# Adding a per-expert output bias with a matmul in the expert stage instead of with VectorE in the last group

## What was changed

`b2` is no longer added in the last group. With each expert's w2, its row of `b2` is now loaded twice, into partitions 0 and 32 of a part of `scl` that is otherwise zero; VectorE scales the 33 partitions to float16 (partition 32 is then replaced by what rounding left over), and each output tile of the expert stage begins with one more matmul, of 33 rows of ones against these 33 rows. The broadcast loads of `b2`, `b2coef`, `add_b2` (2 x 16 instructions of VectorE) and the wait of silu for them go, and `reg_f` shrinks to `cpair`. Two memsets (the ones, and the zeros of `scl`) are added at the start.

```diff
@@ -117,7 +117,8 @@
         la = reg_c[:, L0:L0 + D]
         lb = reg_c[:, L0 + D:L0 + D + P]
-        assert L0 + D + P <= SLOTS * 3 * PC
+        b2p = reg_c[:, L0 + D + P:L0 + 2 * D + P].bitcast(F16).rearrange("p (s n) -> p s n", s=2)
+        assert L0 + 2 * D + P <= SLOTS * 3 * PC
 
...
@@ -134,9 +135,7 @@
         last_g = reg_c[:, 4 * 3 * PC:4 * 3 * PC + SPC * D].rearrange("p (s d) -> p s d", s=SPC)
         last_x = reg_c[:, 4 * 3 * PC + SPC * D:4 * 3 * PC + 2 * SPC * D].rearrange("p (s d) -> p s d", s=SPC)
-        reg_f = sb("reg_f", [P, KT * D], F32)
-        cpair = reg_f[:, :].bitcast(F16).rearrange("p (h k f) -> p h k f", h=2, k=KT)
-        b2rows = reg_f[:, :].rearrange("p (n d) -> p n d", n=2 * B)
+        cpair = sb("cpair", [P, 2, KT, D], F16)
         stack = sb("stack", [P, NRAW], F16)
...
@@ -151,11 +150,13 @@
         tbias = sb("tbias", [P, 2, NTERM], F32)
         ascl = sb("ascl", [P, KT, 3 * NB], F32)
+        b2r = scl[:, 1:3, :]
 
         ident = sb("ident", [P, P], F32)
         ident3 = sb("ident3", [P, P], F32)
         ident64 = sb("ident64", [P, P], F16)
         ones = sb("ones", [P, P], F32)
+        ones16 = sb("ones16", [P, P], F16)
         share = sb("share", [P, NST, 2], F32)
...
@@ -372,6 +371,9 @@
                 if w == 0:
                     sp.dma_start(b1t[:, slot, :], b1[bass.ds(j, 1), :, :].rearrange("a p k -> p (a k)")).then_inc(b1_in[slot], 16)
+                else:
+                    for row in (0, 32):
+                        sp.dma_start(b2r[row:row + 1, slot, :], b2[bass.ds(j, 1), :]).then_inc(b2_in[slot], 16)
                 sp.dma_start(wstage[:, w, :].rearrange("p (k f) -> p k f", k=KT),
...
@@ -409,10 +412,6 @@
                              source[:, s, :]).then_inc(stored[s], 16)
 
-            sp.wait_ge(x1_ps, 16)
-            for n in range(2 * B):
-                j = sp.value_load(idx[0:1, n:n + 1], min_val=0, max_val=E - 1)
-                sp.dma_start(b2rows[:, n, :], b2[bass.ds(j, 1), :].to_broadcast([P, D])).then_inc(b2_in, 16)
             for s in range(SPC):
...
@@ -607,7 +606,6 @@
                             else:
                                 act.wait_ge(fm_in[s], 16 * c + 16)
-                            act.wait_ge(b2_added, SPC * c + s + 1)
                             gate = (last_g if last else fin_g)[:, s, :]
...
@@ -635,7 +633,9 @@
             vector.memset(epst[:, :], EPS)
             vector.memset(ones[:, :], 1.0)
-            vector.memset(idx[:, :], 0).then_inc(setup_done, 2)
+            vector.memset(ones16[:, :], 1.0).then_inc(setup_done, 1)
+            vector.memset(idx[:, :], 0)
+            vector.memset(b2r, 0.0).then_inc(setup_done, 1)
             vec.sem_inc(hmix_ready, 2)
...
@@ -750,7 +750,6 @@
                     link(vector.scalar_tensor_tensor(coef[:, :, choice, :], rt[:, 4 + choice, :].rearrange("p (b s) -> p b s", b=B),
                                                      1.0 / WS, rt[:, 6, :].rearrange("p (b s) -> p b s", b=B), ALU.mult, ALU.mult))
-                    link(vector.tensor_tensor(b2coef[:, choice, :], rt[:, 4 + choice, :], rt[:, 6, :], ALU.mult))
 
...
@@ -847,6 +846,11 @@
                         if t == 0:
                             w_low(n, 1)
+                            vec.wait_ge(b2_in[slot], 32 * b + 32)
+                            vector.tensor_scalar(b2p[0:33, slot, :], b2r[0:33, slot, :], WS, None, ALU.mult).then_inc(b2_hi, 1)
+                            vec.wait_ge(b2_hi, n + 1)
+                            vector.scalar_tensor_tensor(b2p[32:33, slot, :], b2r[32:33, slot, :], WS, b2p[32:33, slot, :],
+                                                        ALU.mult, ALU.subtract).then_inc(b2_ready, 1)
                         if t == 3:
...
@@ -915,23 +919,6 @@
                 vector.tensor_tensor(hffn[:, r, 1, :], h32[:, r % 2, :], hffn[:, r, 0, :], ALU.subtract).then_inc(h_ready, 1)
 
-            def add_b2(c, batch, tiles, last):
-
-                gate = last_g if last else fin_g
-                for s in tiles:
-                    t = SPC * c + s
-                    if last:
-                        vec.wait_ge(lm_in, 16)
-                    else:
-                        vec.wait_ge(fm_in[s], 16 * c + 16)
-                    vector.scalar_tensor_tensor(gate[:, s, :], b2rows[:, 2 * batch, :], b2coef[:, 0, col(t, 1)], gate[:, s, :],
-                                                ALU.mult, ALU.add).then_inc(b2_half, 1)
-                for s in tiles:
-                    t = SPC * c + s
-                    vec.wait_ge(b2_half, t + 1)
-                    vector.scalar_tensor_tensor(gate[:, s, :], b2rows[:, 2 * batch + 1, :], b2coef[:, 1, col(t, 1)], gate[:, s, :],
-                                                ALU.mult, ALU.add).then_inc(b2_added, 1)
-
             def base(c, s, last):
...
@@ -994,16 +980,9 @@
                 if g == 1:
                     vec.wait_ge(down_read, 4 + SPC * NCH)
-                if g < len(GROUPS) - 1:
-                    with vec.Fori(0, NCH - 1) as c:
-                        body(g, c, False)
-                    body(g, NCH - 1, False)
-            g = len(GROUPS) - 1
-            vec.wait_ge(b2_in, 16 * 2 * B)
-            with vec.Fori(0, NCH // B) as c:
-                body(g, c, False, 0)
-            body(g, NCH - 2, False, 1)
-            body(g, NCH - 1, True, 1)
+                with vec.Fori(0, NCH - 1) as c:
+                    body(g, c, False)
+                body(g, NCH - 1, g == len(GROUPS) - 1)
 
...
@@ -1067,6 +1046,7 @@
                             mm(ps[:, ABA + 1, :], lb[64:64 + R, :], la[64:64 + R, :], start=True, stop=True).then_inc(aba_ps, 1)
                     pe.wait_ge(w_ready[1], n + 2)
+                    pe.wait_ge(b2_ready, n + 1)
                     for s in range(8):
...
@@ -1081,10 +1061,11 @@
 
                         pe.wait_ge(hmix_ready, 8 * n + 4 * c + 6)
+                        mm(ps[:, OUT + s % 2, :], ones16[0:33, :], b2p[0:33, slot, :], start=True, stop=False)
                         tok = slice((s % SPC) * P, (s % SPC + 1) * P)
                         for f in range(KT):
                             last = three(ps[:, OUT + s % 2, :], lambda h: hmix[:, c, h, f, tok],
-                                         lambda h: wpair[:, 1, h, f, :], f == 0, f == KT - 1)
+                                         lambda h: wpair[:, 1, h, f, :], False, f == KT - 1)
                         last.then_inc(out_ps, 1)
...
```

More of the change, by code:

```diff
@@ L178, in build @@
         coef = sb("coef", [P, B, 2, NST // B], F32)
-        b2coef = sb("b2coef", [P, 2, NST], F32)
         rk = sb("rk", [1, 12, B], F32)
@@ L220, in build @@
         b1_in = [sem(f"b1_in{r}") for r in range(2)]
-        b2_in = sem("b2_in")
-        b2_half = sem("b2_half")
-        b2_added = sem("b2_added")
+        b2_in = [sem(f"b2_in{r}") for r in range(2)]
+        b2_hi = sem("b2_hi")
+        b2_ready = sem("b2_ready")
         pre_ps = sem("pre_ps")
@@ L315, in build @@
         FINAL_AT = [{1: (), 2: (0, 1), 3: (2, 3)}, {1: (0, 1, 2), 2: (3,), 3: ()}]
-        BIAS_AT = [{1: (0, 1), 2: (2, 3), 3: ()}, {1: (0, 1, 2, 3), 2: (), 3: ()}]
         VEC_ATTN, SCA_ATTN = [], []
@@ L387, in _ @@
             sp.wait_ge(amerged, 4 * 4 + 4)
+            sp.wait_ge(b2_ready, 2 * B)
             with sp.Fori(0, UNITS) as u:
@@ L954, in output, with body @@
                 vector.tensor_tensor(tokens[:, s, :], gate[:, s, :], tokens[:, s, :], ALU.add).then_inc(fout, 1)
-            def body(g, c, last, batch=None):
+            def body(g, c, last):
                 first, n = GROUPS[g]
@@ L971, in body @@
                     if new is None:
-                        add_b2(c, batch, BIAS_AT[last][v], last)
                         for s in FINAL_AT[last][v]:
```

## What the kernel has to compute

```python
def expert_outputs(h, w1, b1, w2, b2):
    pre = einsum('bsd,edf->ebsf', h, w1) + b1[:, None, None, :]
    act = stack([tanh(pre[0]), gelu(pre[1]), silu(pre[2])])
    return einsum('ebsf,efd->ebsd', act, w2) + b2[:, None, None, :]

def moe(h, ...):
    top_val, top_idx = top_k(softmax(router_logits), 2)
    top_val = top_val / (sum(top_val) + 1e-08)
    for i in range(2):
        j = top_idx[:, 0, i]                       # one expert per batch
        moe_out = moe_out + top_val[..., i:i + 1] * expert_out[j, batch_idx]

xn = layernorm(x)
s  = attention_and_mlp(xn)        # x1 = xn + o(xn);  s = x1 + down(silu(gate(x1)) * up(x1))
g  = silu(moe(xn))
return x + s * g
```

## Baseline

| what | value |
|---|---|
| time, median of 3 runs | 765.2 us (763.8 to 766.44) |
| time of the profiled execution | 765.2 us |
| its span in the trace | 763.5 us |
| mean granted clock of TensorE | 0.971 of full |
| TensorE matmul busy (PE) | 706.1 us, 92%, 3482 instructions |
| VectorE busy (DVE) | 553.6 us, 73%, 931 instructions |
| ScalarE busy (ACT) | 400.9 us, 53%, 649 instructions |
| the chain that ended last | PE 79%, DVE 9%, issue 4%, DMA 4%, ACT 2% |
| TensorE waits of the last 160 us | one, of 4.8 us, for VectorE |

### One profiled run, no edit

How to read it: one execution, slowest core, us unless ns; L and a number is a source line. 1 busy time by engine, 2 the same in 40 slices (tenths; PEclk the granted TensorE clock), 3 DMA queues, 4 the chain that set the end, 5 groups by cost and what they waited for, 6 DMA issues and landing times.

```text
span 763.5 us, 11620 instructions
## 1 busy us (share of the span) xinstructions
PE 706.1 (92%) x3482; PEld 332.1 (43%) x3482; DVE 553.6 (73%) x931; ACT 400.9 (53%) x649; POOL 10.0 (1%) x11
## 2 busy tenths in 40 slices
PE   2149999999999899999999999999999999999994
PEld 2144444444444444554554444444444444444441
DVE  6388859787597888577677686776857765268887
ACT  4168868387874666565766553645536442122211
POOL 4000000000000000000000000000000000000000
PEclk9568999999999999999999999999999999999998
DMA  9753022251205222031112111111111330115411
GB/s 198 129 174 119 29 99 70 73 209 38 85 0 202 74 83 71 12 84 55 55 56 83 53 30 55 55 56 54 30 56 55 90 129 0 56 56 165 163 57 55
DMA packets 33349, 61.34 MB, mean 80 GB/s; under 512 B 5152, under 2 KB 5536, under 8 KB 33248
## 3 DMA queue, kind: packets, MB, share of 16 engines
q1 hardware_dynamic: 32128, 54.95, 23.3%
q0 software_dynamic: 1184, 5.96, 3.2%
HBM read 52.51 MB, written 8.39 MB: 80 GB/s over the span
## 4 chain that ended last, share of the span: by engine, by line
PE 79%; DVE 9%; issue 4%; DMA 4%; ACT 2%; SPq 1%; DVEq 0%; ACTq 0%
PE ps L1015 25%; PE ps L1017 25%; PE ps L1016 25%; DMA reg_b<-in_x 3%; DVE suma L762 2%; PE ps L1114 1%; PE ps L1157 1%; ACT term L476 1%; PE ps L1097 1%; DVE reg_a L677 1%; DMA reg_b<-in_w 1%; DVE bst L656 1%; DVE stack L811 1%; PE ps L1067 1%; PE ps L1068 1%
## 5 line engine op out<-in xcount | busy, mean ns | idle before, releaser
L476 ACT ACTIVATE term<-codes,tbias 128x512 f32<-128x512 int32 x290 | 190.4, 715 | 11.1 <-DMA codes<-in_unit_codes 11.1
L1015 PE MATMUL ps<-reg_b,reg_c 128*128 (+1 forms) x448 | 169.8, 379 | 1.7 <-DVE reg_b L903 1.7
L1016 PE MATMUL ps<-reg_b,reg_c 128*128 (+1 forms) x448 | 169.8, 379 | 0.0
L1017 PE MATMUL ps<-reg_b,reg_c 128*128 (+1 forms) x448 | 169.8, 379 | 0.0
L762 DVE SCALAR_TENSOR_TENSOR suma<-term,suma 128x512 f32<-128x512 f32 x174 | 119.3, 686 | 16.5 <-ACT term L476 14.2
L911 DVE SCALAR_TENSOR_TENSOR reg_d<-ps,reg_d 128x512 f32<-128x512 f32 x56 | 38.6, 689 | 95.3 <-PE ps L1017 88.5
L581 ACT ACTIVATE reg_d<-reg_d 128x512 f16<-128x512 f32 x56 | 35.4, 631 | 114.6 <-DVE reg_d L911 114.6
L1015 PE MATMUL ps<-reg_c,reg_d 128*128 128x512 f16 x224 | 85.6, 382 | 4.8 <-DVE reg_d L916 4.8
L1016 PE MATMUL ps<-reg_c,reg_d 128*128 128x512 f16 x224 | 85.6, 382 | 0.0
L1017 PE MATMUL ps<-reg_c,reg_d 128*128 128x512 f16 x224 | 85.4, 381 | 0.0
L577 ACT ACTIVATE reg_d<-ps 128x512 f32<-128x512 f32 x56 | 33.3, 594 | 75.7 <-PE ps L1017 75.6
(11 more groups left out here) (140 smaller groups left out, 896.1 us busy)
## 6 DMA issues: line engine op xcount, KB each, us to landing
codes<-in_unit_codes SPq DMA_DIRECT2D x42, 256.0 KB, 2.7
scl<-in_unit_scales SPq DMA_DIRECT2D x84, 128.0 KB, 3.0
reg_b<-in_w SPq DMA_DIRECT2D x9, 1024.0 KB, 5.3
codes<-in_attn_codes SPq DMA_DIRECT2D x16, 256.0 KB, 2.7
m_store<-reg_c POOLq DMA_DIRECT2D x2, 2048.0 KB, 9.7
reg_e<-m_store SPq DMA_DIRECT2D x12, 256.0 KB, 4.7
reg_e<-in_x SPq DMA_DIRECT2D x12, 256.0 KB, 5.0
out<-reg_e SPq DMA_DIRECT2D x12, 256.0 KB, 2.5
```

The source lines that it names most:

```text
L476: nc.scalar.activation(term[:, e, :], codes_k, ACT.Relu, bias=tbias[:, ws, e:e + 1], scale=NF4_TERMS[e][0] * (WS if ws else 1.0)).then_inc ...
L1015: mm(dst, stationary(0), moving(0), start=first, stop=False)
L1016: mm(dst, stationary(0), moving(1), start=False, stop=False)
L1017: return mm(dst, stationary(1), moving(0), start=False, stop=last)
```

## Forecast, written ahead of the run

TensorE was taken to bound the kernel in both stages touched. 765.2 + 6.9 (added matmuls) - 5.6 (earlier end) = 766.5 us, plus about half a microsecond for the change of shape: 767.0 us, 8 times in 10 between 763.6 and 770.2.

## Measured

The kernel now needs 0.75% more time.

The changed kernel takes 771.16 us (median of 4 runs, 770.07 to 771.92), the kernel before 765.17 us on the same chip. The ratio is 1.0075 with a 95% interval of 1.0062 to 1.0087. The forecast was 767.0 us with a range of 763.6 to 770.2, so the time lies above the range.

A forecast was written before the change was run, and what follows sets the result against it.

The forecast's parts named there:

- the plain matmuls: Expert stage: one added matmul for each of 32 output tiles, 0.216 us each whatever its rows, 6.9 us in full.
- the end: Last chunk: without eight VectorE bias instructions TensorE's wait and slow clock go, 4.8 + 0.8 = 5.6 us earlier.
- the price of the change of shape: Expert stage, entering the bias matmul's shape: up to 0.09 us more each, up to 3 us; about half a microsecond summed.
- the other 24 bias instructions of VectorE: First three chunks of the last group: removing VectorE's bias work gives nothing, since TensorE doesn't wait there.
- loads, split and memsets: Eight small loads and eight VectorE split instructions fall into slack; two setup memsets run while x loads: no cost.

## Review

### Why the prediction was wrong, and where it was right

**The main cause of the slow-down.** The bias matmul works on 33 rows between neighbours of 128 rows, and TensorE pays some 0.1 us for going into that shape and 0.1 us for coming out of it, 32 times. With the same matmul over 128 rows (95 of them useless for the result) the kernel took 764.8 us instead of 771.16, no different from the kernel before (ratio 1.0005, 0.9988 to 1.0021). Only the row count was changed, in the matmul and in the scaling of its operand, so 6.4 of the 12.2 us that the 32 matmuls cost (771.16 us with them, 758.94 us without) are this toll; it is 6.0 us if each kernel is set against its own runs of the kernel before, 765.17 and 764.76 us. The rest, 5.8 us, is the plain matmuls. Against these 12.2 us stand 6.2 us that the end of the kernel gained.

**Wrong: the price of the change of shape.** The forecast had a row that showed a step of 0.31 us where 0.22 was the rule, into a 48-row matmul. It named "up to 0.09 us more" and up to 3 us in all, and then put half a microsecond into the sum. Measured for 33 rows: into the shape 0.31 us, out of it 0.31 to 0.32 us, together 0.20 us more per tile, 32 x 0.2 = 6.4 us. Two errors lie in that one term. The observed 0.09 us was treated as a risk instead of a price, and only the way in was counted. (The rows did not show the way out by itself: that matmul is a float32 one, and float32 ones over 16 rows follow it.) With 0.09 us for either side, 32 x 0.18 = 5.8 us, the same sum would have come to 772.3 us. The term was mis-sized by 5.9 us, which is the whole miss (771.2 - 767.0 = 4.2 us) and more; the plain matmuls (1.1 us below their forecast) and the end (0.6 us above its gain) gave 1.7 us back. The 1.1 us isn't clear of the scatter of the two medians behind it.

What decides is not that the row count differs from the neighbours' but that it is at most half of the array: 65 rows gave steps of 0.22 us and 764.99 us, 64 rows steps of 0.31 and 0.32 us and 771.66 us (one run). The toll belongs to the change, not to the small matmul: with the 33-row matmul issued twice in a row, the second followed the first after 0.23 us. The Trainium skill, page "TensorEngine Tiling (Array Packing)", section "Tiling Modes", lists modes of 64-row tiles beside the one of 128 rows and says under "Key Properties" that changing the mode drains TensorE. The traces fit this: the border lies between 64 and 65 rows, and around the small matmul the weight loads come late (0.30 us after the start of the matmul before, where they otherwise start with it). That it is a change of mode and a drain, and not another hold of the weight load at the same border, no run here shows.

**Right, with a small discount: the matmul itself costs 0.216 us whatever its rows, and in full.** 32 x 0.216 = 6.9 us was forecast. The version over 128 rows minus the version without the bias matmul is 764.8 - 758.94 = 5.9 us. The missing 1 us fits the waits for VectorE that TensorE had in this stage (0.9 us in the kernel before, 1.0 us without the bias matmul) and that a longer stage takes up, though 1 us isn't clear of the scatter of these two medians.

**Right in mechanism, short by half a microsecond: the end.** The forecast was that without the bias work VectorE has the last hidden tile ready in time, so that TensorE's only wait near the end goes, and with it the half clock behind it: 4.8 us of wait and 0.8 us of clock, 5.6 us. The traces show 4.92 and 1.23, 6.2 us. With the bias left out of the last chunk alone, eight VectorE instructions and ScalarE's wait for them, the kernel before fell from 764.96 to 759.45 us, by 5.5 us (3.7 to 6.8). Those eight stood ahead of the last hidden tile in VectorE's program. Without them TensorE never stops there, so its granted clock doesn't stand at half (0.50) for eight matmuls, which ran 0.43 us apart after the wait, and VectorE's last four gates don't wait for those.

**Right: the other 24 bias instructions of VectorE were free.** The forecast gave nothing for those of the first three chunks, as TensorE doesn't wait there. Relieving the last chunk alone gives the same 502.1 us from the stage with the merged weights to the end as removing all 32.

**Right: loads, split and memsets cost nothing that can be measured.** The forecast put the small loads, the split of the bias on VectorE and the two memsets at nothing. With all of them in place and the matmul left out, the kernel took 758.94 us, as fast as the kernel before with the last chunk relieved (759.45 us).

The balance: 765.2 + 12.2 (the 32 matmuls: 5.8 plain, 6.4 toll) - 6.2 (the end, from the traces) = 771.2 us; measured 771.16.

### What to carry to other kernels

When a small matmul is slipped between full ones on a busy TensorE, read what the neighbours' starts do on both sides of an existing matmul of such a shape, count the way in and the way out, and multiply by the number of places; a row of 0.31 us among rows of 0.22 is a price, not a risk; where only one side can be read, count it twice as an estimate. A contraction of 33 or 64 rows pays here; padded with zeros it adds no columns to stream, and took 764.8 us over 128 rows and 765.0 us over 65 rather than 771.2 us. Two small matmuls in a row pay the toll once. An engine that is 73% busy can still hold up the last tile: look at what stands ahead of it in program order near the end, since there a wait of 4.8 us also cost 1.2 us through the clock.

### What the runs showed of the hardware that was not expected

- The toll begins between 65 and 64 rows, not at "fewer than 128", for a matmul among neighbours of 128 rows: steps of 0.22 us with 65 rows, of 0.31 and 0.32 us with 64.
- It doesn't show as idle time. In the expert stage TensorE counts as busy for 167.00 of 167 us with it, since each matmul's 0.38 us reaches over the step of 0.31 us. Only the starts and the number of instructions in the window (728 against 746) tell of it.
- At the start of the expert stage 7 to 13 matmuls ran at half the granted clock, differing from trace to trace of nearly the same code. At 0.21 us each, two traces can differ by over 1 us for this alone, so where a stage holds such a start, the slow matmuls are counted before two traces are compared.
- From the first matmul with the merged weights to the end, each of the seven traces without the eight late bias instructions takes 502.1 us, and the kernel before 508.3 us. Twenty runs of the kernel before scatter from 762.2 to 766.9 us, while this stretch repeats to 0.1 us from trace to trace: a comparison by stage can be finer than one of whole times.
